# A fractional Fourier and convolution kernel: the first 36 channels transformed over full rows, their sums of squares on VectorE

## What was changed

For the channels below 36 the fold is left out: the normalised rows are split into high and low part as two halves, and `second` multiplies both halves with a full-width table (`Gfull`), 24 matmuls of 512 columns. The result is a full row, which one VectorE copy takes out of PSUM; the odd part, the butterflies and the two small transfers for the middle element fall away for these channels. The sum of squares of these channels moves from GpSimd to VectorE. The folded tables, which the later channels use, are built in steps 4 to 6, and the load of raw rows stands later in the step of the transfer queue.

```diff
@@ constants, tables
+    WIDE = 36
...
+        Gfull = sb("Gfull", [P, 2, NB, 3, H], F16)
...
+        def wide(m):
+            return m < WIDE
+
+        def row_halves(m):
+            return raw[:, m // 2 % RAWS, m % 2].rearrange("p k (f w) -> p f k w", f=2)
...
@@ sync
             def load_raw(p):
-                wait(sp, "fold_done", p - RAWS + 1)
+                if wide(2 * (p - RAWS)):
+                    wait(sp, "raw_lo", 2 * (p - RAWS) + 2)
+                else:
+                    wait(sp, "fold_done", p - RAWS + 1 - WIDE // 2)
...
-                if channel(n):
+                if channel(n) and not wide(n):
                     load_mid(n)
...
@@ gpsimd
-            pool.wait_ge(S["gcol_hi"], 1)
-            for j in range(2):
-                part, hi, lo = gcol_part(j)
-                ins = G.tensor_tensor(lo, part, hi, ALU.subtract)
-            ins.then_inc(S["gcol_lo"], 1)
+            pool.wait_ge(S["gfull_hi"], 1)
+            for k, rows in enumerate(g_rows):
+                ins = G.tensor_tensor(Gfull[:, 1, k, 1:3, :], rows, Gfull[:, 0, k, 1:3, :], ALU.subtract)
+            ins.then_inc(S["gfull_lo"], 1)
...
             def channel_lo(m):
                 p, c = divmod(m, 2)
                 pool.wait_ge(S["raw_hi"], m + 1)
+                if wide(m):
+                    G.tensor_tensor(split[:, p % 2, 1, :, c], row_halves(m), split[:, p % 2, 0, :, c], ALU.subtract)\
+                        .then_inc(S["raw_lo"], 1)
+                    return
...
             for n in range(FIRST, LAST + 1):
-                if channel(n - 2):
+                if n == 5:
+                    folded_table_lo()
+                if channel(n - 2) and not wide(n - 2):
                     sum_of_squares(n - 2)
...
@@ scalar
             def channel_hi(m):
                 p, c = divmod(m, 2)
-                act.wait_ge(S["fold_done"], p + 1)
                 wait(act, "s1_mm", 2 * p - 2)
+                if wide(m):
+                    act.wait_ge(S["norm_done"], p + 1)
+                    A.copy(split[:, p % 2, 0, :, c], row_halves(m)).then_inc(S["raw_hi"], 1)
+                    return
+                act.wait_ge(S["fold_done"], p + 1 - WIDE // 2)
...
+                if n == 4:
+                    folded_table_hi()
+                if n == 6:
+                    folded_table_minus()
...
-                if channel(n - 1):
+                if channel(n - 1) and not wide(n - 1):
                     odd_part(n - 1)
...
@@ vector
+            def full_rows(m):
+                dve.wait_ge(S["s2_mm"], m + 1)
+                wait(dve, "ang_done", m - 3)
+                V.tensor_copy(trf[:, m % 4].rearrange("p j i w -> p j (i w)"), psum[:, 2:4, :]).then_inc(S["y_free"], 1)
...
+            def sum_of_squares(m):
+                dve.wait_ge(S["sq_done"], m + 1)
+                V.tensor_tensor(sq[:, m % 2, 0], sq[:, m % 2, 0], sq[:, m % 2, 1], ALU.add).then_inc(S["sum_done"], 1)
...
-                if n % 2 == 0 and channel(n + 2):
+                if n % 2 == 0 and channel(n + 2) and not wide(n + 2):
                     fold_pair((n + 2) // 2)
+                if channel(n - 2) and wide(n - 2):
+                    sum_of_squares(n - 2)
...
                 if channel(n - 1):
-                    butterflies(n - 1)
+                    (full_rows if wide(n - 1) else butterflies)(n - 1)
...
@@ tensor
             def second(m):
-                pe.wait_ge(S[f"zmid_in{m % 2}"], 2 * loads(m, 2))
                 pe.wait_ge(S["z_lo"], m + 1)
                 wait(pe, "y_free", m)
+                if wide(m):
+                    for j in range(2):
+                        terms = [(f, ri, zt, gt) for f in range(2) for ri in range(2) for zt, gt in ((0, 0), (0, 1), (1, 0))]
+                        for f, ri, zt, gt in terms:
+                            ins = T.matmul(psum[:, 2 + j, :], Z[:, m % 2, f, zt, ri, P * j:P * j + P],
+                                           Gfull[:, gt, f, 1 - ri:3 - ri, :].rearrange("p i n -> p (i n)"),
+                                           start=(f, ri, zt, gt) == terms[0], stop=(f, ri, zt, gt) == terms[-1])
+                    ins.then_inc(S["s2_mm"], 1)
+                    return
+                pe.wait_ge(S[f"zmid_in{m % 2}"], 2 * loads(m - WIDE, 2))
...
```

More of the change, by code:

```diff
@@ L111, in frft_conv_kernel @@
         wmax = sb("wmax", [P, 3])
-        names = """consts_in w_in setup_p setup_v setup_a setup_mm g_ready parts_done gcol_hi gcol_lo gcol_ready mid_in link
+        names = """consts_in w_in setup_p setup_v setup_a setup_mm g_ready parts_done gcol_hi gcol_lo gcol_ready gfull_hi gfull_lo gfull_ready sum_ready mid_in link
             st1_bn st1_v st1_p st1_read st1_a link1 norm_done fold_done raw_hi raw_lo
@@ L170, in gcol_part @@
             return (part, *(Gcol[:, t, base + n:base + 3 * n].rearrange("p (i n) -> p i n", i=2) for t in range(2)))
+        g_rows = [full.rearrange("p (i n) -> p i n", i=2) for full in (g_sum, parts[:, 2, :])]
         def minus_im(j):
@@ L259, in _ @@
             for n in range(FIRST, LAST + 2):
-                if n % 2 and 2 * RAWS <= n + 13 < NCH:
-                    load_raw((n + 13) // 2)
                 if units_at(n - 1):
@@ L275, in _ @@
                     store_out(chunk_at(n, -2))
+                if n % 2 and 2 * RAWS <= n + 13 < NCH:
+                    load_raw((n + 13) // 2)
                 if stat2_at(n, -8):
@@ L285, in _, with folded_table_lo @@
             G.memset(Gmid[:, :], 0.0).then_inc(S["setup_p"], 1)
-            pool.wait_ge(S["gcol_hi"], 1)
-            for j in range(2):
-                part, hi, lo = gcol_part(j)
-                ins = G.tensor_tensor(lo, part, hi, ALU.subtract)
-            ins.then_inc(S["gcol_lo"], 1)
+            pool.wait_ge(S["gfull_hi"], 1)
+            for k, rows in enumerate(g_rows):
+                ins = G.tensor_tensor(Gfull[:, 1, k, 1:3, :], rows, Gfull[:, 0, k, 1:3, :], ALU.subtract)
+            ins.then_inc(S["gfull_lo"], 1)
+            def folded_table_lo():
+                pool.wait_ge(S["gcol_hi"], 1)
+                for j in range(2):
+                    part, hi, lo = gcol_part(j)
+                    ins = G.tensor_tensor(lo, part, hi, ALU.subtract)
+                ins.then_inc(S["gcol_lo"], 1)
             def channel_lo(m):
@@ L358, in _, with folded_table_hi, folded_table_minus @@
             A.activation(grid[:, 1, :], grid[:, 1, :], ACT.Sin).then_inc(S["setup_a"], 1)
[L360 to L370, removed]
+            act.wait_ge(S["sum_ready"], 1)
+            for k, rows in enumerate(g_rows):
+                ins = A.copy(Gfull[:, 0, k, 1:3, :], rows)
+            ins.then_inc(S["gfull_hi"], 1)
+            act.wait_ge(S["gfull_lo"], 1)
+            for t in range(2):
+                ins = A.activation(Gfull[:, t, :, 0, :], Gfull[:, t, :, 2, :], ACT.Copy, scale=-1.0)
+            ins.then_inc(S["gfull_ready"], 1)
+            def folded_table_hi():
+                for j in range(2):
+                    part, hi, lo = gcol_part(j)
+                    ins = A.copy(hi, part)
+                ins.then_inc(S["gcol_hi"], 1)
+            def folded_table_minus():
+                act.wait_ge(S["gcol_lo"], 1)
+                for j in range(2):
+                    _, hi, lo = gcol_part(j)
+                    for im, to in zip((hi[:, 1, :], lo[:, 1, :]), minus_im(j)):
+                        ins = A.activation(to, im, ACT.Copy, scale=-1.0)
+                ins.then_inc(S["gcol_ready"], 1)
             def root_of_variance1(s):
@@ L557, in _ @@
             link(V.tensor_tensor(g_sum, parts[:, 0, :], parts[:, 1, :], ALU.add))
-            rows = [full.rearrange("p (i n) -> p i n", i=2) for full in (g_sum, parts[:, 2, :])]
+            rows = g_rows
             for j in range(2):
-                V.tensor_scalar(Grow[:, 0, j], rows[j], ROW_SCALE / G_SCALE, None, ALU.mult)
+                ins = V.tensor_scalar(Grow[:, 0, j], rows[j], ROW_SCALE / G_SCALE, None, ALU.mult)
+            ins.then_inc(S["sum_ready"], 1)
             link(V.tensor_copy(mid[0:1, 0, 0:2, :], rows[1][0:1, :, 0:EW]))
@@ L611, in fold_pair @@
                 k, s = p % 2, p % RAWS
-                wait(dve, "raw_lo", 2 * (p - 2) + 2)
+                if not wide(2 * (p - 2)):
+                    wait(dve, "raw_lo", 2 * (p - 2) + 2)
                 dve.wait_ge(S["norm_done"], p + 1)
@@ L623, in rows_lo @@
                                 Z[:, m % 2, :, 0].rearrange("p f i r -> p f (i r)"), ALU.subtract).then_inc(S["z_lo"], 1)
+            def full_rows(m):
+                dve.wait_ge(S["s2_mm"], m + 1)
+                wait(dve, "ang_done", m - 3)
+                V.tensor_copy(trf[:, m % 4].rearrange("p j i w -> p j (i w)"), psum[:, 2:4, :]).then_inc(S["y_free"], 1)
             def butterflies(m):
-                dve.wait_ge(S["odd_done"], m + 1)
+                dve.wait_ge(S["odd_done"], m + 1 - WIDE)
```

(2 more changed lines are left out.)

## The computation

```python
def _frft2d(x, ax, ay):                      # x: complex, along W, then along H
    y = _frft_1d(x, ay)                      # chirp, FFT, chirp, inverse FFT, chirp
    return jnp.swapaxes(_frft_1d(jnp.swapaxes(y, -1, -2), ax), -1, -2)

def _L0_conv_ref(x, alpha, w):
    Y = _frft2d(x.astype(jnp.complex64), alpha, alpha)
    out = jnp.concatenate([jnp.abs(Y), jnp.angle(Y) / PI], axis=1)
    return jnp.einsum('oc,bchw->bohw', w, out).astype(x.dtype)

# x is (4, 32, 256, 256) float32; _gn is a group norm with 16 groups
x = x + _L0_conv_ref(_gn(x), L0_conv_alpha, L0_conv_w)
x = x + _L1_conv_ref(_gn(x), L1_conv_weight)   # 5x5 circular convolution on reflect-padded rows
```

## The kernel as it stood

| | before |
|---|---|
| time, median of 3 runs | 1944.78 us (1942.72 to 1944.79) |
| time of the profiled execution | 1942.22 us |
| its span | 1940.4 us |
| busy, share of the span: PE, VectorE, ScalarE, GpSimd | 86%, 72%, 68%, 72% |
| chain that ended last, by engine | PE 57%, DVE 16%, POOL 12%, ACT 8% |
| 150 to 390 us: VectorE's fold, L617 and L618, mean of one | 1204 and 1745 ns |
| 150 to 390 us: VectorE's butterflies, L629 and L630, mean of one | 674 and 673 ns |
| 150 to 390 us: VectorE's statistics L575 and signed angle L638, mean of one | 681 and 678 ns |
| 200 to 300 us: ScalarE's odd part, L397 and L398, mean of one | 562 and 173 ns |
| 200 to 300 us: ScalarE's angle, L416 and L417, without the table load | 630 and 613 ns |
| 150 to 390 us: GpSimd's sum of squares, L319, mean of one | 1271 ns |

### One profiled run, no edit

How to read it: one execution, slowest core, us unless ns; L and a number is a source line. 1 busy time by engine, 2 the same in 40 slices (tenths; PEclk the granted TensorE clock), 3 DMA queues, 4 the chain that set the end, 5 groups by cost and what they waited for, 6 DMA issues and landing times.

```text
span 1940.4 us, 25587 instructions
## 1 busy us (share of the span) xinstructions
PE 1659.6 (86%) x8424; PEld 878.8 (45%) x8424; DVE 1404.4 (72%) x2078; ACT 1316.0 (68%) x1836; POOL 1403.4 (72%) x1096
## 2 busy tenths in 40 slices
PE   1666767678887689999999899999999988999999
PEld 0344434434444445455555455455555533334443
DVE  6788888888888988788889888788888643334111
ACT  1488888887776788777778798776778862224442
POOL 0578887876776899877778899877788973326553
PEclk8889888989998899999999999999999999999999
DMA  3122222257773234767753345667632258864332
GB/s 99 33 88 77 88 77 88 77 197 250 272 248 105 93 104 147 246 246 242 266 173 110 115 132 202 223 239 260 240 127 93 93 193 306 297 229 129 122 122 81
DMA packets 226067, 316.73 MB, mean 163 GB/s; under 512 B 18065, under 2 KB 159889, under 8 KB 225937
## 3 DMA queue, kind: packets, MB, share of 16 engines
q1 hardware_dynamic: 225936, 315.11, 48.0%
HBM read 179.77 MB, written 134.74 MB: 162 GB/s over the span
## 4 chain that ended last, share of the span: by engine, by line
PE 57%; DVE 16%; POOL 12%; ACT 8%; issue 6%; DMA 0%; SPq 0%; ACTq 0%; DVEq 0%
PE psum L856 26%; PE psum L810 12%; PE psum L821 9%; PE psum L835 8%; POOL sq L331 2%; POOL sq L324 2%; POOL pol L327 2%; POOL raw L302 2%; POOL split L297 2%; DVE Z L622 1%; ACT L416 1%; DVE pol L638 1%; ACT Z L391 1%; ACT L411 1%; DVE fold L618 1%
## 5 line engine op out<-in xcount | busy, mean ns | idle before, releaser
L856 PE MATMUL psum<-conv_in,convw 128*128 128x512 f16 x2880 | 649.2, 382 | 30.5 <-DVE outs L661 28.9
L821 PE MATMUL psum<-Grow,split 128*128 128x512 f16 x1536 | 405.0, 420 | 100.8 <-DVE Z L622 100.7
L856 PEld LDWEIGHTS psum<-conv_in,convw 128*128 128x128 f16 x2880 | 277.7, 97 | 394.5 <-issue 38.8
L835 PE MATMUL psum<-Gcol,Z 128*128 128x258 f16 (+1 forms) x3072 | 387.2, 273 | 22.7 <-DVE trf L630 22.5
L835 PEld LDWEIGHTS psum<-Gcol,Z 128*128 128x128 f16 x3072 | 298.9, 98 | 112.4 <-issue 64.4
L821 PEld LDWEIGHTS psum<-Grow,split 128*128 128x128 f16 x1536 | 160.7, 108 | 309.1 <-issue 178.1
L810 PE MATMUL psum<-arena,mixw 128*128 128x512 f32 x512 | 251.6, 615 | 40.9 <-issue 40.9
L435 ACT ACTIVATE outs<-psum,gn 128x512 f32<-128x512 f32 x128 | 99.7, 779 | 258.1 <-PE psum L856 220.4
L405 ACT ACTIVATE sq<-trf 128x512 f32<-128x512 f32 x256 | 147.1, 622 | 176.6 <-DVE trf L630 172.6
L315 POOL TENSOR_TENSOR conv_in<-x1t,conv_in 128x1560 f16<-128x1560 f32 x64 | 204.4, 3193 | 83.5 <-ACT conv_in L429 83.5
L622 DVE TENSOR_TENSOR Z<-psum,Z 128x1024 f16<-128x1024 f32 x128 | 155.3, 1213 | 129.5 <-ACT Z L391 129.5
(11 more groups left out here) (148 smaller groups left out, 2279.5 us busy)
## 6 DMA issues: line engine op xcount, KB each, us to landing
pol_dram<-pol SPq DMA_DIRECT2D x128, 512.0 KB, 3.1
arena<-pol_dram SPq DMA_DIRECT2D x128, 512.0 KB, 5.4
x1t<-x_dram SPq DMA_DIRECT2D x64, 640.0 KB, 4.7
raw<-x SPq DMA_DIRECT2D x64, 512.0 KB, 4.6
arena<-x SPq DMA_DIRECT2D x128, 256.0 KB, 5.2
x_dram<-arena SPq DMA_DIRECT2D x256, 128.0 KB, 2.7
out<-outs SPq DMA_DIRECT2D x256, 128.0 KB, 2.2
Zmid<-Z SPq DMA_DIRECT2D x256, 2.0 KB
```

The source lines that it names most:

```text
L821: ins = T.matmul(psum[:, f, :], split[:, k, xt, f, c, kb, :], Grow[:, gt, kb].rearrange("p i r -> p (i r)"), start=(kb, xt, gt) == terms[0 ...
L835: ins = T.matmul(dst, Z[:, m % 2, f, zt, ri, P * j:P * j + P], Gcol[:, gt, c0:c0 + 2 * w], start=(ri, zt, gt) == terms[0], stop=f == 1 and ...
L856: ins = T.matmul(psum[:, 5 + n, :], convw[:, b % 2, wt, (0, 2, 1)[n], kx, :], conv_in[:, k % 2, xt, blocks, 4 - kx:4 - kx + W], start=(kx, ...
```

## On the chip

Run time went down by 1.6%.

| | before | after |
|---|---|---|
| time, median of 4 runs | 1943.75 us | 1910.43 us (1909.73 to 1911.38) |
| ratio after to before | | 0.9836, 95% interval 0.9818 to 0.9853 |
| span of the profiled execution | 1940.4 us | 1908.6 us |
| busy, share of the span: PE, VectorE, ScalarE, GpSimd | 86%, 72%, 68%, 72% | 89%, 72%, 68%, 71% |
| granted clock over the span | 0.949 | 0.971 |

The account below looks back on a forecast made before the run. The prediction took a ScalarE and VectorE loop to bound the first 36 channels, TensorE close behind. A gain of 36 x 0.7 = 25 us, less about 2 us for the folded table, gave 1921 us, range 1898 to 1942.

Parts of the forecast that it names:

- a loop of ScalarE and VectorE sets the pace: First 36 channels, 9.6 us each: no engine is full, ScalarE and VectorE work in a loop sets this, TensorE close behind.
- Which operations are in the loop: Before, per channel: squares, angle, cast, low part, signed angle, statistics, butterflies, 8.7 us before handovers; every second channel adds the fold.
- The loop forecast for after: First 36 channels after the change: one copy of 1.2 us replaces the butterflies; about 8.5 us, 8.9 with handovers and group arithmetic.
- The size of the gain per channel: First 36 channels: 0.7 us gained in each, 36 x 0.7 = 25 us in all.
- the odd part's 0.73 us of ScalarE work goes out: First 36 channels: the change takes ScalarE's odd part, 0.73 us, out, along with the fold and GpSimd's sum.
- the sum's move is worth nothing by itself: First 36 channels: GpSimd loses its 1.27 us sum, VectorE gains 0.7 us, little of it in the loop.
- TensorE's doubled columns fit and its clock holds: First 36 channels: 36 matmuls need 8.25 us a channel at the fast rate, just under the loop; the rate should hold.
- The forecast rival: First 36 channels: pauses slow TensorE's first transform, 10.4 us a channel, costing 29 us, so 1974 us; slower by over 0.2%: 0.12.
- 2 us for building the folded table later: Building the folded table later, among running channels, takes about 2 us off the gain.
- all later stages only shift: Stages after the first 36 channels: they only shift in time, with no further gain or loss counted.

## Review

### Why the prediction was right in direction and somewhat low in size

**Main cause.** The change gained 33.3 us (1943.75 to 1910.43 us) because two chains that paced the channels in turn, both over ScalarE and VectorE, were shortened together. In half of the steps before, a channel's squares waited for the butterflies and these for ScalarE's odd part: 8.95 us from one cast to the next. In one step of four the fold, in VectorE's queue ahead of the low part, held everything behind it for 2.65 us, and that step took 10.78 us. The fourth step, 10.24 us, holds group arithmetic and hardly changed (10.19 after). With one copy in place of odd part and butterflies alone, the kernel took 1947.46 us, slightly more than before (1941.34); with the fold left out alone it took 1922.45 us, 18.9 us less. The traces divide the time of the 28 channels from 8 to 36 (272.5 us before): leaving out the fold took 12.8 us off, the copy in place of odd part and butterflies 8.8 more, and the sums on VectorE 4.0 more, which leaves 246.9 us. That is 8.82 us a channel instead of 9.73. The doubled matmuls have no part in it: with the old widths the same channels took 247.4 us.

**That a loop of ScalarE and VectorE sets the pace:** right, and so it stayed, though TensorE is close behind (2.75 + 5.34 = 8.09 us of work in a shortest step of 8.13). With the column transform cut back to its old widths, the kernel after took 1907.63 us instead of 1910.43, and its steps did not change.

**Which operations are in the loop: this step failed.** The prediction put low part, signed angle and statistics into the loop before and counted 8.7 us, so that the change could take only 0.2 us from a step without a long fold and had to find the rest in the fold. That loop was the right one in the fold step of 10.78 us and in the group step of 10.24. In the two steps of 8.95 us the loop went from the cast through the root (a table load of 1.28, then 0.72 and 0.61) and the odd part to the butterflies. The row that told it stands in the timeline of before:

```profile
244.30 0.69 DVE L629 TENSOR_TENSOR trf<-psum,odd 128x508 f32<-128x508 f32 x1 [0.67 <-ACT trf L398]
```

VectorE was idle for 0.67 us ahead of the butterflies, released by the odd part. The loop forecast for after is the one that came, but its parts do not add up as forecast: 8.5 us were counted, and the shortest steps are 8.13, since neighbours on one engine overlap a little (two squares of 0.62 us take 1.15). A step of 8.95 us fell to 8.13, 0.82 where 0.2 was forecast. That 8.7 came near 8.95 was luck: it is another sum.

**The size of the gain per channel: mis-sized because of that.** 0.7 us were forecast (9.6 to 8.9) and 0.91 measured (9.73 to 8.82). Channels 8 to 36 gave 25.6 us and the first eight nothing, so that 25.4 us stood at channel 36. That this is nearly the 36 x 0.7 = 25 us of the forecast is luck too: fewer channels gained, and each gained more.

**That the odd part's 0.73 us of ScalarE work goes out:** true, but its amount did not matter, its place did. With two copies of that length put back into ScalarE's program, for which nothing waits, the kernel took 1912.04 us, 1.6 above the kernel after, and ScalarE's idle time ahead of the squares fell from 25.9 to 12.0 us in 200.

**That the sum's move is worth nothing by itself:** the prediction took GpSimd's 1.27 us out and gave it no price. With the sums back on GpSimd the kernel took 1915.05 us, 4.6 more than the kernel after, and the 28 channels from 8 to 36 took 4.0 us more. The traces show 2.5 of these in VectorE's signed angle, which is in the loop and took 1.2 to 1.6 us instead of 0.68 in more of the steps, beside GpSimd's products.

**That TensorE's doubled columns fit and its clock holds:** right. 24 matmuls of 512 columns took 5.34 us, where 5.5 was estimated, and the granted clock between 150 and 350 us rose from 0.88 to 1.00 (0.91 with the old widths). The forecast rival, pauses that drop TensorE's row transform to 4.69 us and make the kernel slower, did not come true. The Trainium skill, in "TensorE: Matmul & The Clock Gate", section "HAM oscillation — how this bites in real kernels", says that pauses in matmul work bring the clock down to its lower level; the trace agrees, with 4.69 us for twelve matmuls behind a pause of 5.39 us and 2.75 us behind one of 1.39.

**2 us for building the folded table later:** not measured by itself. The first eight channels gained nothing in all (132.34 and 132.56 us at the cast of channel 8), and the wide matmuls are what cost the time there: with the old narrow ones the way from channel 0 to channel 8 took 61.37 us instead of 70.09, and 68.01 before. Where in these eight steps TensorE is waited for was not followed up.

**That all later stages only shift:** they gained a further 3.5 us between channels 36 and 40. Before, TensorE stood idle for 4.1 us ahead of the first mixing and was then slow (four matmuls in 3.75 us, the next twelve in 4.91, where the granted clock was 0.62); after, the pause was 2.56 us and they took 1.96 and 2.75, at 1.00. Why the pause became shorter was not followed up. The last 2.4 us, scattered over channels 40 to 127, stay unexplained.

### What to carry to other kernels

Where no engine is full, follow one period from an instruction to the same instruction of the next round, and step at every wait to what released it; a sum of plausible operations can come out near the measured period (8.7 against 8.95 us) and still be the wrong chain. Look at every step of a pattern: here one chain closed two steps of four and another the other two. Two chains of nearly the same length have to be shortened together. Measured alone, a part of the change can come out as nothing and still be worth 9 us of a stage beside the others. Work taken off an engine counts only if something waits behind it (0.73 us a channel put back on ScalarE did not lengthen a step), and work on an engine that waits anyway can be free in the running stage (half the matmul columns here) and still cost 6 to 9 us at the start. Once the chain runs through VectorE's queue, whatever lengthens an instruction there is paid in full.

### What the runs showed of the hardware

The length of VectorE's fold depended on what GpSimd did. At the start of the kernel before, with GpSimd idle, its two long parts took 0.68 us each (timeline: start, length, operation):

```profile
54.76 0.68 DVE L617 TENSOR_TENSOR fold<-raw 128x508 f32<-128x508 f32 x1
...
55.36 0.68 DVE L618 TENSOR_TENSOR fold<-raw 128x508 f32<-128x508 f32 x1
```

In the running stage, with GpSimd's tensor operations beside them, the same instructions took up to 1.82 and 1.75 us (1.20 and 1.75 in the mean between 150 and 390 us). The Trainium skill, in "SBUF — State Buffer", section "Who interferes with whom", says that a VectorE instruction with two inputs in SBUF contends with a GpSimd instruction that reads SBUF; the trace agrees with these numbers. So the fold cost in its place more than twice what its size alone would, and leaving it out removed that too.

The signed angle, which also reads two operands from SBUF, behaved alike. It took 0.68 us when GpSimd's instruction was over or nearly over as it began, and up to 1.18, 1.55 and 1.74 us otherwise, in three of the kernels. It then ended 0.54 or 0.55 us behind GpSimd's instruction: at 286.75 behind 286.21 in the step of 9.20 us of the kernel with the one copy and the fold, at 240.86 behind 240.31 in a step of the kernel after. The fold did the same, at 251.17 behind 250.63 and at 252.85 behind 252.30 in the kernel before. In these rows, then, what such an instruction loses goes by how much of GpSimd's instruction is left when it begins. The low part, with one operand in PSUM, and the copy out of PSUM kept to 1.21 to 1.23 and 1.20 to 1.23 us between 130 and 390 us.

The clock of TensorE had an effect far from the change, where mixing begins. Between the casts of channels 38 and 39 the granted clock was 0.62 before and 1.00 after, and the step took 13.65 and 9.82 us. The other kernels lie between: 12.38 us at 0.72 with the fold left out alone, 11.20 us at 0.85 with the odd part's time put back.
